# Expert weights stored quarter by quarter in DRAM, each load one whole quarter

## The edit

In DRAM each of W1 and W2 was a matrix of 128 rows of 2,048 numbers, and a quarter was a block of 512 columns of it: 128 pieces of 2 KB, 8 KB apart. Now the host stores the four quarters one behind the other, as an array 4x128x512, and a load takes one of them whole: 256 KB without a gap. The place in SBUF, the order of the loads and their waits are as they were.

```diff
--- before.py
+++ after.py
@@ -423,7 +423,7 @@
                     if i >= 2:
 
                         sp.wait_ge(w_lo_made, i - 1)
-                    sp.dma_start(w_raw[i], (w1, w2)[i % 2][:, quarter(i // 2)]).then_inc(w_loaded[i], 16)
+                    sp.dma_start(w_raw[i], (w1, w2)[i % 2][i // 2]).then_inc(w_loaded[i], 16)
                 for b in range(BLOCKS):
                     if s == LOAD_X[b]:
                         load_x(b)
@@ -1018,6 +1018,10 @@
         t = items_padded(v.T)
         return t.reshape(TILES, P, len(v)).transpose(1, 0, 2).reshape(P, TILES * len(v))
 
+    def quarters(v):
+
+        return v.reshape(P, 4, QUARTER).transpose(1, 0, 2)
+
     consts = np.zeros((P, C_END), f32)
     consts[:, C_ID:C_ID + P] = np.eye(P, dtype=f32)
     consts[:, C_WU:C_WU + D] = a["L0_gnn_W_user"].T
@@ -1040,8 +1044,8 @@
         selector[[e, E + e], e * PER:(e + 1) * PER] = 1.0
     shared = {
         "itemT": items_padded(a["L0_gnn_item_feat"]).T,
-        "w1": a["L0_ffn_W1"].reshape(E, D, HC, PER).transpose(1, 2, 0, 3).reshape(D, HC * P),
-        "w2": a["L0_ffn_W2"].reshape(E, HC, PER, D).transpose(0, 2, 1, 3).reshape(P, HC * D),
+        "w1": quarters(a["L0_ffn_W1"].reshape(E, D, HC, PER).transpose(1, 2, 0, 3).reshape(D, HC * P)),
+        "w2": quarters(a["L0_ffn_W2"].reshape(E, HC, PER, D).transpose(0, 2, 1, 3).reshape(P, HC * D)),
         "consts": consts,
         "selector": selector,
         "start": start,
```

## The computation

```python
# x (10000, 128), adj (10000, 10000)
h = item_feat @ W_item.T + b_item                      # (10000, 128)
x = x + relu(adj @ h + ln(x) @ W_user.T + b_user)
# mixture of 8 experts, the best 2 of each row, W1 (8, 128, 256), W2 (8, 256, 128)
z = ln(x)
logits = z @ Wg + bg + bias
vals, idx = top_k(logits, 2)
combine = scatter(softmax(vals), idx)                  # (10000, 8), two nonzero
hid = relu(einsum('td,edh->teh', z, W1) + b1)
y = einsum('teh,ehd->ted', hid, W2) + b2
x = x + einsum('ted,te->td', y, combine)
```

## Where the time went without the edit

| what | value |
|---|---|
| median of 3 runs | 266.38 us (265.73 to 266.69) |
| profiled execution, span of its slowest core | 263.3 us |
| spans of the 8 cores | 249.4 to 263.3 us |
| busy: TensorE, VectorE, ScalarE, GpSimd | 88%, 81%, 65%, 25% |
| data moved by DMA | 60.37 MB in 20,304 packets, mean 229 GB/s |
| chain that ended last | TensorE 56%, DMA 25%, VectorE 10%, issue 4%, ScalarE 3% |

### Profiler output for the unedited kernel

The page is one execution under the profiler, slowest core; times in us unless marked ns, Lnnn a source line. Parts: engine busy times, 40 slices in busy tenths (PEclk is TensorE's granted clock), DMA queues, the critical chain, the costliest instruction groups (busy, mean ns, idle before and its releaser), DMA issues.

```text
span 263.3 us, 3798 instructions; the slowest of 8 cores (249.4 to 263.3 us)
## 1 busy us (share of the span) xinstructions
PE 232.5 (88%) x1226; PEld 198.5 (75%) x1226; DVE 213.4 (81%) x387; ACT 170.4 (65%) x245; POOL 65.6 (25%) x50
## 2 busy tenths in 40 slices
PE   2775995999609993999999999999999999999995
PEld 2674995999508872888888887888878788887783
DVE  0578995898566997699799969999986995798994
ACT  1346753676366737396959768897757866947661
POOL 0100021010041300345080004522002327835641
PEclk9979799899957998699999999999999999999999
DMA  6999999977998999979997999999999800001001
GB/s 137 290 313 303 317 255 293 277 247 187 264 263 308 282 256 305 320 240 258 292 316 225 283 300 345 307 316 333 310 284 314 348 5 0 1 0 41 0 0 39
DMA packets 20304, 60.37 MB, mean 229 GB/s; under 512 B 2311, under 2 KB 4036, under 8 KB 20286
## 3 DMA queue, kind: packets, MB, share of 16 engines
q1 hardware_dynamic: 20286, 60.14, 73.8%
HBM read 59.49 MB, written 0.64 MB: 228 GB/s over the span
## 4 chain that ended last, share of the span: by engine, by line
PE 56%; DMA 25%; DVE 10%; issue 4%; ACT 3%; DVEq 0%; SPq 0%; ACTq 0%
PE acc L439 12%; DMA hid_sb<-itemT_dram 12%; PE acc L440 12%; PE acc L441 12%; DMA raw<-adjT_dram 10%; DVE adj_lo L756 6%; DMA xT_sb<-w_dram 4%; PE hid L452 3%; PE hid L439 3%; PE hid L441 3%; PE hid L440 3%; PE y L439 2%; PE y L441 2%; PE y L440 2%; ACT adj_hi L588 1%
## 5 line engine op out<-in xcount | busy, mean ns | idle before, releaser
L588 ACT ACTIVATE adj_hi<-raw 128x1000 fp32r<-128x1000 f32 (+1 forms) x109 | 107.3, 992 | 42.2 <-DMA raw<-adjT_dram 37.4
L756 DVE TENSOR_TENSOR adj_lo<-raw,adj_hi 128x1000 fp32r<-128x1000 f32 x97 | 118.5, 1241 | 14.6 <-ACT adj_hi L588 13.7
L439 PE MATMUL acc<-adj_hi,h_hi 128*128 128x500 f32 (+1 forms) x234 | 88.1, 376 | 0.9 <-DVE adj_lo L756 0.7
L440 PE MATMUL acc<-adj_lo,h_hi 128*128 128x500 f32 (+1 forms) x234 | 84.8, 362 | 0.0
L441 PE MATMUL acc<-adj_hi,h_lo 128*128 128x500 f32 (+1 forms) x234 | 84.6, 362 | 0.0
L439 PEld LDWEIGHTS acc<-adj_hi,h_hi 128*128 128x128 f32 x234 | 46.4, 198 | 7.3 <-issue 2.5
L441 PEld LDWEIGHTS acc<-adj_hi,h_lo 128*128 128x128 f32 x234 | 46.1, 197 | 6.2
L702 POOL TENSOR_TENSOR hid_lo<-hid_sb,hid_hi 128x500 fp32r<-128x500 f32 (+1 forms) x22 | 32.8, 1499 | 71.9 <-ACT hid_hi L588 64.3
L440 PEld LDWEIGHTS acc<-adj_lo,h_hi 128*128 128x128 f32 x234 | 46.5, 199 | 4.6
L622 ACT ACTIVATE pre<-hid,cst 128x250 f32<-128x250 f32 (+1 forms) x32 | 18.1, 567 | 9.8 <-PE hid L441 8.5
L452 PE MATMUL hid<-x1T,hid_sb 128*128 128x128 f32 x80 | 14.6, 342 | 10.9 <-DMA hid_sb<-itemT_dram 10.8
(11 more groups left out here) (122 smaller groups left out, 303.4 us busy)
## 6 DMA issues: line engine op xcount, KB each, us to landing
raw<-adjT_dram SPq DMA_DIRECT2D x97, 500.0 KB, 7.2
hid_sb<-itemT_dram SPq DMA_DIRECT2D x19, 256.0 KB, 8.1
x1T<-w_dram SPq DMA_DIRECT2D x4, 256.0 KB, 8.3
xT_sb<-w_dram SPq DMA_DIRECT2D x4, 256.0 KB, 10.3
raw<-adjT_dram SPq DMA_DIRECT2D x2, 250.0 KB, 4.5
xT_sb<-xT_dram SPq DMA_DIRECT2D x2, 250.0 KB, 6.7
x_rows<-x_dram SPq DMA_DIRECT2D x2, 224.0 KB
raw<-adjT_dram SPq DMA_DIRECT2D x1, 375.0 KB, 5.9
```

The lines of the kernel that those rows point to most:

```text
L439: pe.matmul(out, hi, m_hi, start=start, stop=False)
L440: pe.matmul(out, hi, m_lo, start=False, stop=False)
L588: return act.activation(out, in_, ACT.Copy)
L756: last = dve.tensor_tensor(adj_lo[:, c % LO_RING, 0:n], raw[:, c % RING, 0:n], adj_hi[:, c % HI_RING, 0:n], ALU.subtract)
```

## Timing with the edit

New time over old: 0.9843, so faster.

The kernel takes 261.70 us (median of 4 runs, 261.23 to 262.05) against 266.06 us before (265.00 to 266.69). The ratio is 0.9843 with a 95% interval of 0.9814 to 0.9871: 4.4 us, or 1.6%, faster. That is outside the range that was given.

A forecast was written before the change was run, and what follows sets the result against it. The prediction held the first part load-bound and the end TensorE-bound; of 0.8 us of queue time saved, 0.3 us could reach the end, less a part taken back: 0.2 us off 266.38 gave 266.2 us, between 264.4 and 267.9.

The forecast's parts named there:

- what bounds the kernel where the change acts: Up to about 104 us loads hold the kernel, DMA engines busy 95 and 98%; after 208 us TensorE is the limit.
- Wrong step 1: Weight loads in the one queue: landing in 8.3 and 10.3 us against 8.1 for items, so removing the 8 KB step saves little.
- Wrong step 2: Eight weight loads, 2 MB, about 7.7 us of queue time; stepped rows costing 10% over plain ones make 0.8 us.
- Wrong step 3: At most three loads fall near the chain's DMA waits: 0.3 us can reach the end, later chunks take back part.
- That packed quarters are read more slowly: Weight loads: sixteen engines read one 256 KB stretch from fewer DRAM banks, slower; about 268.0 us, slower by over 0.5% 0.19.
- That other landings leave TensorE's clock low for longer: Around the DMA waits: reordered chunks keep TensorE's clock, 0.56, low longer; about 268.0 us, slower by over 0.5% 0.19.

## Review

### Why the prediction was wrong

The forecast was 266.2 us, hardly any change, with a range of 264.4 to 267.9 us; the kernel took 261.70 us.

**Main cause: the 8 KB step between the pieces made the weight loads slow, and it is gone.** In the kernel before, a load read 128 pieces of 2 KB at 8 KB from each other. With the pieces 10 KB apart, still as a whole matrix and not packed, the kernel took 258.3 us where the kernel before took 263.8 us on that chip (261.9 us by the six shortest of its 17 runs); packed it took 259.2 us against 264.4 us on another. The sum of data moved is the same. Packets of 2,048 bytes that start after 58 us, three quarters of them weights, took 147 ns before, in two traces, and 98, 95 (packed) and 100 ns (10 KB step). Packing as such is not the cause.

The Trainium skill, in "DMA: Bandwidth & Descriptors", section "Latency and other measured facts", gives lower copy rates for rows that lie large powers of two apart, and names a few KiB of padding, or a contiguous layout, as the remedy. The remedy holds here: 2 KB of padding brought the packets from 147 to 100 ns. Its figures are for pitches from 512 KiB to 8 MiB and fall as the pitch grows; from 8 to 64 KB that did not hold here, as the run with 64 KB between the pieces had packets of 116 ns and was no slower than before (259.9 us). Why 8 KB is the worst of the steps tried stays open.

**Right: what bounds the kernel where the change acts.** Loads did hold it there, and the change did come through the queue. The packed kernel with 1.2 MB less of weight traffic took 256.1 us, 2.1 us less than the 10 KB kernel on the same chip, so weight bytes in the queue are on the path.

**Wrong step 1: the step between rows was judged cheap from the times to landing.** The item loads, with rows 40,448 bytes apart, landed after 8.1 us and the weight loads after 8.3 and 10.3 us, and the difference was put down to what stood ahead in the queue. But one step says nothing of another: 10 KB costs nothing that was seen, 8 KB does. And a time to landing is mostly the queue: the 10.3 us was that of one core, and with the medians of all eight cores averaged these loads went from 8.3 to 7.9 us only, while the mean of the packets of their size after 58 us went from 147 to 98 ns.

**Wrong step 2: the size, 10% of the loads' time or 0.8 us.** In a program that does nothing but load, about 10% is borne out: twelve weight loads took 13.7 us at 8 KB and 12.4 us at 10 KB. With adjacency loads between them, as in the kernel, it was more: six loads cost 1.1 us more than packed and 1.8 us more than at 10 KB. In the kernel itself the packets after 58 us alone give (146.9 - 98.1) ns x 1,018 packets / 16 engines = 3.1 us of queue time on every core, and the earlier ones (125.5 - 123.6) x 2,688 / 16 = 0.3 us. So the term of 0.8 us measured about 3.4 us by packet time. Against it stand longer adjacency packets: 203.0 ns against 193.9 in the traces of the result, which over 12,416 packets and 16 engines is 7.1 us, and 197.7 against 196.0, or 1.3 us, in a second pair of traces of the same two kernels. So the sum over packets is not what the queue gained. How far the queue really was ahead shows at the eighth weight load, issued on average 2.1 us earlier in the first pair and 4.0 us in the second.

**Wrong step 3: that 0.3 us of it can reach the end and buffers take part of that back.** The mean span of the eight cores fell from 257.1 to 253.8 us on one chip and, with the 10 KB step, from 256.8 to 254.2 us on another. So most of the cost reached the end, not 0.3 us. In the run with less traffic 3.2 us of packet time became 2.1 us (against the 10 KB kernel on the same chip) to 3.1 us (against the packed kernel on another), two thirds to all of it; at that rate 3.4 us would give 2.2 to 3.3 us, an estimate that agrees with the 3.3 and 2.6 us above. In the runs of the result itself the mean core moved less, from 257.6 us (one run) to 257.0 (four), and the slowest core from 263.3 to 259.6 us, so there nearly all of the gain is in the next point. This goes with the longer adjacency packets; why they were so long there stays open.

**Missing step: the slowest of eight cores.** The sum was made for one core. With the stepped loads the cores also lie further apart. Before, the slowest core lay 4.5 to 5.1 us above the mean of the eight on three chips; packed 3.2 us, with 10 KB 2.0 us, with 64 KB 3.0 us. That is 1.9 of the 5.2 us gained on the chip where the packed kernel was run again (5.1 - 3.2). With W1 packed and W2 stepped, packets and mean core went about half way (116 ns, 255.5 us), but the slowest core stayed 5.6 us above the mean and the time at 263.2 us. What drives the cores apart isn't shown. By the third weight load the standard deviation between cores was already 1.9 and 1.7 us in two traces of before, and 0.4 to 0.8 us in those of the packed and the 10 KB kernel; but with just the two loads ahead of it stepped it was 1.0 us, and with just these two packed 1.0 us as well.

The Trainium skill says in "HBM Reference", section "Specifications (TRN2)", that the two cores of a domain share its bandwidth. No run here shows which cores share. The cores 6 and 7 got 236 and 338 GB/s from 33 to 39.5 us in one trace of before, but 312 and 267 in the other, so it stays open whether a slow load on one core frees bandwidth for its neighbour.

**The rivals of the forecast did not come about.** That packed quarters are read more slowly: in the program of loads alone twelve packed ones took 12.7 us, against 13.7 us at 8 KB and 12.4 us at 10 KB. That other landings leave TensorE's clock low for longer: the granted clock, averaged over the eight cores, was 0.963 before and 0.965 after.

**Open:** how the parts add up. With only the first two loads stepped the kernel took 259.5 us and with only the last six 260.4 us, where all eight cost 4 to 5 us. Both of these kernels hold the weights in DRAM in both forms, and the fully packed one wasn't run on their chip, so the place in DRAM may have a part in it.

### What to carry to other kernels

Look at the step between the rows of each load, and try one padded by some KB before anything else; it needs no change on the chip, and here 10 KB for 8 KB did all that packing did. Compare the mean time of packets of one size between loads, not the median time to landing, which hides it behind the queue; and look at the packets of the other loads too, which here got longer when these got shorter. And for a program on eight cores whose time is that of the slowest, look at the spans of all: here 1.9 of 5.2 us of gain came from a smaller distance between the slowest core and the mean.

### What the runs showed of the hardware

- 256 KB loads of 2 KB pieces, twelve together on all cores, mean of two rounds that differ by 1.1 to 1.9 us: 13.72 us at a step of 8 KB, 13.28 at 16, 13.15 at 24, 13.07 at 4, and 12.42 to 12.71 us at 2, 6, 10, 12, 32 and 64 KB. A larger power of two is not worse. Inside the kernel 64 KB isn't free: packets of 116 ns, against 98 and 95 packed, 100 at 10 KB and 147 at 8 KB.
- The 8 KB step costs more beside other traffic: packets of 118 ns against 91 ns packed with adjacency loads between them, 110 against 107 ns alone.
- With the weight packets shorter, the adjacency packets of the same queue came out longer: 203.0 against 193.9 ns in one pair of traces, 197.7 against 196.0 in another.
- The same program on cores that never wait for each other ends 249 to 263 us after its start on different cores of one execution. The distance from the mean to the slowest core, 4.5 to 5.1 us, was 2.0 to 3.2 us with the 2 MB of weights (of 60 MB) packed or at a step of 10 or 64 KB in DRAM.
